# Head sums by a block-diagonal matmul, a later shared expert, scatter in bursts, four row buffers, scores taken by pairs of heads

## The chip, the cores and the metric

One Trainium2 chip, one of its cores. The metric is the device time of one execution of the program in microseconds; the kernel before was run three times and once more under the profiler.

## The reference, cut to what matters

Four layers work one after the other on x of 8 batches x 512 tokens x 256 features, each on a layer norm of x and added to it.

```python
x = x + L0_attn(layernorm(x))   # "mixer": 16 heads of 16, gated linear recurrence, then an MLP
x = x + L0_ffn(layernorm(x))    # "experts": top 2 of 8 experts and one shared expert
x = x + L1_attn(layernorm(x))   # "delta": gated delta rule, 8 heads
x = x + L1_ffn(layernorm(x))    # "select": attention over the 256 tokens with the largest gate

# mixer
q = q * rsqrt(mean(q * q over the 16 features of a head) + eps)
y = sigmoid(g) * (q * memory) + (1 - sigmoid(g)) * v
# experts
_, idx = top_k(softmax(xt @ gate_w.T) + gate_b, 2)
routed = sum over e of comb[e] * (swiglu((xt @ w1 + b1) * (xt @ w3 + b3)) @ w2 + b2)
shared = swiglu((xt @ sw1 + sb1) * (xt @ sw3 + sb3)) @ sw2 + sb2
# select, 16 heads of 16, 256 selected tokens
attn = softmax(einsum('bqhd,bkhd->bhqk', q, k) / 4)
```

All of it is float32. The change touches the mixer, the experts and the select layer; the delta layer is as before.

## The kernel before, in words

The four layers are four stages, one after the other, each with a program written by hand for every engine: TensorE (`block.tensor`), ScalarE (`block.scalar`), VectorE (`block.vector`), GpSimd (`block.gpsimd`), and SyncE (`block.sync`), which issues the DMAs. The order on an engine is the order in which the functions are called; semaphores join the engines. There is no scheduler. Stage boundaries are at about 516, 1745 and 3325 us.

**Mixer** (lines 76 to 424). Step b of a loop over 9 works on batch b in its first half (norm, projection, recurrence, gate, output projection) and on batch a = b - 1 in its second half (second norm, MLP). TensorE's order in a step is `turn_h`, `project` parts 0 to 5, `turn_h2`, `project` parts 6 to 9, `sum_heads`, `widen(a)` (L227), `spread_heads` (L197, L201), `narrow(a)` (L236), `project_out(b)` (L208). The norm of q: `sum_heads` (L189) multiplies the squares of q by a 128x16 matrix of ones into 16 sums for each token; `head_norm` on VectorE (L381, then the twelve lines of `rsqrt`, L65 to L70) takes the inverse root of tiles of 128x64; `spread_heads` turns them (L197), ScalarE copies the turned tile (L313), and a matmul of 16 rows (L201) spreads them over the 256 features in PSUM, where `mix` (L388 to L393) multiplies them in. VectorE's order in a step is `second_norm(a)`, `states(b)`, `layer_norm(b + 1)`, `head_norm(b)`, `mix(b)`, `finish(a)`. So `project_out(b)` waits for `mix(b)`, and TensorE has `widen` and `narrow` of batch a to do meanwhile. In step 0 there is no batch a.

**Experts** (lines 427 to 1240). For each of the 8 batches the router runs a chain over the engines: norm, transposes (L689), logits (L696), softmax and top 2 on VectorE (`route`), transposes of the weights (L703), bias (L709), accumulate (L1017). The shared expert works `LAG` = 2 batches behind (`up`, L725; `down`, L735): its units are placed between the router's. The last two batches of the shared expert come behind the loop. Once all 8 batches are routed, VectorE works out each row's place, and GpSimd scatters the 64 tiles of 128 rows to DRAM (`xs_d`, L672), sorted by expert, while TensorE does the shared expert's last batches. Then 71 blocks of 128 rows follow: for block j the queue of SyncE loads weights into one of `SLOTS` = 3 buffers and rows into one of 3 buffers `xb` (L622), TensorE turns the rows (`turn_block`, L769), does `up_block` (L781) and `down_block` (L793), VectorE scales the result (L1125) and GpSimd scatters it (L676). A row buffer is free when that scatter has landed, since its indices lie in it.

**Select** (lines 1909 to 2325). Step b prepares batch b and attends for batch a = b - 1. For each of 4 groups n of four heads: `scores` (L2018), row maxima on VectorE in two halves of two heads (`maxima`, L2254), transposes of the maxima (L2028), added to q (L2259), `scores_turned` (L2035), exponentials on ScalarE in two halves (L2182), `values` (L2046). A head has 17 rows of the array at partitions 32i, so the four heads of a group lie in different rows of it. Both score functions fill the same PSUM banks 0 to 3, one for each head; `scores(n)` waits until both halves of the exponentials of group n - 1 have been read.

```python
        else:
            pe.wait_ge(s["ex"], a * PAIRS + 2 * n)
        for j in range(ST_):
            for i in range(QUAD):
                m = pe.matmul(ps[:, i, j * SEL:(j + 1) * SEL], ...)
```

## Time and profile before

| | us |
|---|---|
| median of three runs | 3875.96 |
| lowest and highest | 3862.33, 3881.23 |
| the profiled execution, its own time | 3874.07 |
| its span, first to last instruction | 3872.3 |
| TensorE busy in the span | 3290.6 (85%) |
| VectorE busy | 2310.2 (60%) |
| ScalarE busy | 1363.6 (35%) |
| mean granted clock of TensorE | 0.862 of full |

How to read it: one matmul of the program in float32 leaves two records for the matmul and two for the weight load. TensorE's clock is granted at two levels, 2.4 GHz (1.00) and 1.2 GHz (0.50). Ends of matmuls are modelled, so the starts are what counts.

### The profile page before, as it was taken

Reading aid. Unit: us, or ns where it says so; the run is one execution under the profiler, and the core shown is the slowest. Engines: PE = TensorE matmul, PEld = TensorE weight load, DVE = VectorE, ACT = ScalarE, POOL = GpSimd, SP = SyncE. Lnnn points to the kernel's source line nnn. Section 1 sums busy time; section 2 is a strip of 40 time slices with the busy share of each in tenths; the row PEclk is TensorE's granted clock in tenths of the full one; section 3 lists DMA queues with packets and bytes.
Section 4 is the critical chain, followed back from the end, with each engine's and each line's share of the span. In section 5 each row is a group of like instructions: output and inputs, shape, how many; then the busy total and the mean of one; then the engine's idle time right before and its main releaser. Section 6 shows DMA issues by size and latency. Waiting matters only on the chain. (4 is left out here: it accounts for less than half of the span.)

```text
span 3872.3 us, 52785 instructions
## 1 busy us (share of the span) xinstructions
PE 3290.6 (85%) x18826; PEld 2533.1 (65%) x18826; DVE 2310.2 (60%) x5801; ACT 1363.6 (35%) x2723; POOL 158.8 (4%) x158
## 2 busy tenths in 40 slices
PE   6999847888899999936898898989898989478777
PEld 3655534454899999913777676868686869345554
DVE  5455315544677777775585858576767673444442
ACT  2333212221344444413535344444444452123222
POOL 0000000005101001000000000000000000000000
PEclk8999968999999999967797979788888886678777
DMA  1000070003799988752101010110111100100000
GB/s 61 22 11 17 11 146 17 11 6 133 261 316 309 315 311 308 265 177 76 42 15 59 14 54 31 37 34 34 34 34 34 34 20 1 53 12 22 12 17 11
DMA packets 203842, 327.21 MB, mean 85 GB/s; under 512 B 37721, under 2 KB 157682, under 8 KB 202418
## 3 DMA queue, kind: packets, MB, share of 16 engines
q1 hardware_dynamic: 197090, 305.90, 24.0%
q0 software_dynamic: 6480, 17.77, 1.2%
q8 instruction: 160, 2.62, 0.3%
q14 instruction: 112, 0.92, 0.1%
HBM read 275.11 MB, written 48.50 MB: 84 GB/s over the span
## 5 line engine op out<-in xcount | busy, mean ns | idle before, releaser
L781 PE MATMUL ex_ps<-ex_xbT,ex_w 128*128 128x128 f32 x4544 | 532.3, 276 | 0.5 <-issue 0.5
L781 PEld LDWEIGHTS ex_ps<-ex_xbT,ex_w 128*128 128x128 f32 x4544 | 526.0, 193 | 4.5 <-issue 0.9
L910 ACT ACTIVATE ex_t<-ex_ps,ex_b 128x128 f32<-128x128 f32 x568 | 208.5, 367 | 349.9 <-PE ex_ps L781 336.6
L1392 PE MATMUL de_ps<-de_hT,de_w 128*128 128x512 f32 x640 | 306.2, 636 | 27.3 <-DMA de_w<-in_w_kqv_dram 13.8
L1392 PEld LDWEIGHTS de_ps<-de_hT,de_w 128*128 128x128 f32 x640 | 129.0, 206 | 187.8 <-issue 185.8
L725 PE MATMUL ex_ps<-ex_xT,ex_w 128*128 128x512 f32 x512 | 229.9, 605 | 14.7 <-DVE ex_gl L1022 11.4
L1022 DVE SCALAR_TENSOR_TENSOR ex_gl<-ex_ps,ex_b,ex_t 128x128 f32<-128x128 f32 (+1 forms) x316 | 123.6, 391 | 139.0 <-ACT ex_t L910 73.4
L725 PEld LDWEIGHTS ex_ps<-ex_xT,ex_w 128*128 128x128 f32 x512 | 97.2, 194 | 132.7 <-issue 112.8
L1749 DVE SCALAR_TENSOR_TENSOR de_ya<-de_kx,de_taps,de_ya 128x512 f32<-128x512 f32 x192 | 142.5, 750 | 48.7 <-ACT de_ya L1588 44.2
L1022 DVE SCALAR_TENSOR_TENSOR ex_gm<-ex_ps,ex_b,ex_t 128x128 f32<-128x128 f32 (+1 forms) x316 | 121.9, 386 | 71.6 <-ACT ex_t L883 45.2
L180 PE MATMUL mx_ps<-mx_hT,mx_w_in 128*128 128x512 f32 x320 | 142.4, 601 | 8.3 <-ACT mx_hT L267 8.3
L1749 DVE SCALAR_TENSOR_TENSOR de_ya<-de_qx,de_taps,de_ya 128x512 f32<-128x512 f32 x192 | 142.9, 751 | 8.7 <-ACT de_ya L1588 2.6
L793 PE MATMUL ex_ps<-ex_w,ex_hid 128*128 128x256 f32 x568 | 134.5, 380 | 1.8 <-DVE ex_hid L1047 1.8
L1499 PE MATMUL de_ps<-de_PQ,de_DG 64*128 64x64 f32 x512 | 113.4, 419 | 16.4 <-ACT de_PQ L1652 16.4
L1499 PEld LDWEIGHTS de_ps<-de_PQ,de_DG 64*128 64x128 f32 x512 | 110.4, 329 | 20.2 <-ACT de_PQ L1652 20.2
L236 PE MATMUL mx_ps<-mx_w_proj,mx_hid 128*128 128x256 f32 x512 | 122.4, 403 | 0.0
L236 PEld LDWEIGHTS mx_ps<-mx_w_proj,mx_hid 128*128 128x128 f32 x512 | 103.7, 204 | 21.7 <-issue 6.0
L2254 DVE TENSOR_REDUCE se_M<-se_ps 128x4 f32<-128x1024 f32 x64 | 75.4, 1220 | 67.8 <-PE se_ps L2018 67.8
L227 PE MATMUL mx_ps<-mx_h2T,mx_w_fc 128*128 128x512 f32 x256 | 114.6, 606 | 0.8 <-ACT mx_h2T L289 0.8
L2182 ACT ACTIVATE se_PT<-se_ps 128x1024 f32<-128x1024 f32 x64 | 62.0, 1021 | 148.4 <-PE se_ps L2035 148.2
L883 ACT ACTIVATE ex_t<-ex_ps,ex_b 128x512 f32<-128x512 f32 x64 | 44.0, 687 | 197.3 <-PE ex_ps L725 197.3
L180 PEld LDWEIGHTS mx_ps<-mx_hT,mx_w_in 128*128 128x128 f32 x320 | 60.3, 192 | 80.8 <-issue 66.6
(383 smaller groups left out, 6275.5 us busy)
## 6 DMA issues: line engine op xcount, KB each, us to landing
ex_w<-in_w_all_dram SPq DMA_DIRECT2D x144, 1024.0 KB, 6.6
ex_w<-in_w_all_dram SPq DMA_DIRECT2D x72, 512.0 KB, 8.6
de_w<-in_w_kqv_dram SPq DMA_DIRECT2D x80, 256.0 KB, 2.8
de_ab<-alpha_d SPq DMA_DIRECT2D x8, 2048.0 KB, 8.4
ex_xb<-ex_xs_d SPq DMA_DIRECT2D x71, 129.0 KB
ex_xs_d<-ex_blank SPq DMA_DIRECT2D x71, 128.5 KB, 7.9
ex_w<-ex_y_d SPq DMA_DIRECT2D x16, 512.0 KB, 6.1
mx_xin<-in_x_dram SPq DMA_DIRECT2D x8, 512.0 KB, 3.9
```

Of the source, the lines that this page charges most:

```text
L180: m = pe.matmul(ps[:, (n + 2) % 4, :], w_in[:, k, part * DIM + half * P:part * DIM + (half + 1) * P], hT[:, k, :], start=(k == 0), stop=(k ...
L227: m = pe.matmul(ps[:, 4 + f % 2, :], w_fc[:, k, f * P:(f + 1) * P], h2T[:, k, :], start=(k == 0), stop=(k == KT - 1))
L236: m = pe.matmul(ps[:, 6 + t // 2, t % 2 * DIM:(t % 2 + 1) * DIM], hid[:, f, t * P:(t + 1) * P], w_proj[:, f, :], start=(f == 0), stop=(f = ...
L725: m = pe.matmul(ps[:, bank, :], w[:, k, part * HID + c * P:part * HID + (c + 1) * P], xT[:, i % (LAG + 1), k, :], start=(k == 0), stop=(k ...
L781: m = pe.matmul(ps[:, n % 4, x * BLK:(x + 1) * BLK], w[:, k, part * HID + c * P:part * HID + (c + 1) * P], xbT[sx][:, k, :], start=(k == 0 ...
L793: m = pe.matmul(ps[:, 4 + sx, t * DIM:(t + 1) * DIM], hid[:, sx, c, t * P:(t + 1) * P], w2[s][:, c, :], start=(c == 0), stop=(c == HT - 1))
L910: act.activation(t1[:, n % 2, 0:BLK], ps[:, n % 4, 0:BLK], ACT.Identity, bias=b13[s][:, 0, n:n + 1]).then_inc(t1_ready, 1)
L1022: dve.scalar_tensor_tensor(out=out[:, 0:width], in0=in0, scalar=b3[:, 1, n:n + 1], in1=t1[:, n % 2, 0:width], op0=ALU.add, op1=ALU.mult).t ...
L1392: m = pe.matmul(ps[:, n % 2, :], w[:, g % SLOTS, k, n % 2 * P:(n % 2 + 1) * P], hT[:, k, :], start=(k == 0), stop=(k == KT - 1))
L1499: m = pe.matmul(ps[:, 2 + c % 2, hd * HALF:(hd + 1) * HALF], DG[0:HALF, c, hd, :], X11[0:HALF, c % 2, hd, :], start=True, stop=True, skip_ ...
L1749: m = dve.scalar_tensor_tensor(out=ya[:, n % 3, :], in0=xp(n)[:, i:i + SEQ], scalar=taps[:, col_of(n), i:i + 1], in1=ya[:, n % 3, :], op0= ...
L2254: dve.tensor_reduce(M[:, n, :, at].rearrange("p j i -> p i j"), ps[:, 2 * half:2 * half + 2, :].rearrange("p i (j n) -> p i j n", n=SEL), ...
```

## The change

**Mixer.** `head_sum` (256x16) and `head_spread` (16x256) give way to one constant `head_block`, 128x128, with blocks of ones of 16x16. `sum_heads` is now two matmuls of 128x512, with that matrix as weights; each feature's row gets the sum of its head. `spread_heads`, the copy on ScalarE and the copy's tile are gone. `head_norm` now works on tiles of 128x1024 (`rq`, `qv`, `tq`), and `mix` reads `rq` from SBUF.

**Experts.** `LAG` is 3. GpSimd waits for all scatters so far to land before the 9th, 17th and 25th of each round of 32. There are `XROWS` = 4 row buffers. Eight small tiles now share memory with `gs` and `gl`.

**Select.** `scores` and `scores_turned` take heads 0 and 1 of both column halves first, then heads 2 and 3; `scores` waits for one half of the exponentials before each pair.

```diff
-        head_sum = sb("head_sum", [P, KT, HEADS])
-        head_spread = sb("head_spread", [HEADS, DIM])
+        head_block = sb("head_block", [P, P])
-        rq, qv, tq = (sb(n, [P, TT * HEADS]) for n in ("rq", "qv", "tq"))
+        rq, qv, tq = (sb(n, [P, KT, SEQ]) for n in ("rq", "qv", "tq"))
...
             def sum_heads(b):
                 pe.wait_ge(s["q2"], KT * b + KT)
-                pe.wait_ge(s["proj_out"], b * PARTS + 7)
-                for t in range(TT):
-                    for k in range(KT):
-                        m = pe.matmul(ps[:, 0, t * HEADS:(t + 1) * HEADS], q2[:, k, t * P:(t + 1) * P],
-                                      head_sum[:, k, :], start=(k == 0), stop=(k == KT - 1))
+                pe.wait_ge(s["proj_out"], b * PARTS + 8)
+                for k in range(KT):
+                    m = pe.matmul(ps[:, k, :], head_block[:, :], q2[:, k, :], start=True, stop=True)
                 m.then_inc(s["qs"], 1)
-
-            def spread_heads(b):
-                pe.wait_ge(s["proj_out"], b * PARTS + PARTS)
-                pe.wait_ge(s["rq"], b + 1)
-                for t in range(TT):
-                    m = pe.transpose(ps[0:HEADS, 1, t * P:(t + 1) * P], rq[:, t * HEADS:(t + 1) * HEADS], ident[:, :])
-                m.then_inc(s["rqTp"], 1)
-                pe.wait_ge(s["rqT"], b + 1)
-                for k in range(KT):
-                    m = pe.matmul(ps[:, 2 + k, :], head_spread[:, k * P:(k + 1) * P], rqT[:, :], start=True, stop=True)
-                m.then_inc(s["rb"], 1)
...
                 if b is not None:
-                    act.wait_ge(s["rqTp"], b + 1)
-                    act.activation(rqT[:, :], ps[0:HEADS, 1, :], ACT.Copy).then_inc(s["rqT"], 1)
...
-                qnorm(dve.tensor_scalar(qv[:, :], ps[:, 0, 0:TT * HEADS], 1.0 / HDIM, Q_EPS, ALU.mult, ALU.add))
-                rsqrt(dve, qnorm, rq[:, :], qv[:, :], tq[:, :]).then_inc(s["rq"], 1)
+                qnorm(dve.tensor_scalar(qv[:, :, :], ps[:, 0:2, :], 1.0 / HDIM, Q_EPS, ALU.mult, ALU.add))
+                qnorm(rsqrt(dve, qnorm, rq[:, :, :], qv[:, :, :], tq[:, :, :]))
...
-                dve.wait_ge(s["rb"], b + 1)
-                gated(dve.tensor_tensor(y[:, :, :], ch[Q][:, :, :], ps[:, 2:4, :], ALU.mult))
+                gated(dve.tensor_tensor(y[:, :, :], ch[Q][:, :, :], rq[:, :, :], ALU.mult))
...
-    LAG = 2
+    LAG = 3
+    BURST = 8
+    XROWS = 4
-        xb = [sb(f"xb{s}", [P, BT, RW]) for s in range(SLOTS)]
+        xb = [sb(f"xb{s}", [P, BT, RW]) for s in range(XROWS)]
...
-            sp.dma_start(xb[2][:, :, :], rows(xs_d, 2)).then_inc(xb_loaded[2], 16)
+            for j in range(2, XROWS):
+                sp.dma_start(xb[j][:, :, :], rows(xs_d, j)).then_inc(xb_loaded[j], 16)
 
             for j in range(NB - SLOTS):
                 sp.wait_ge(down_ready, BATCH + j + 1)
                 load_block(j + SLOTS, j % SLOTS)
-                sp.wait_ge(y_stored[j % 2], 16 * (j // 2 + 1))
-                sp.dma_start(xb[j % SLOTS][:, :, :], rows(xs_d, j + SLOTS)).then_inc(xb_loaded[j % SLOTS], 16)
+                if j + XROWS < NB:
+                    sp.wait_ge(y_stored[j % 2], 16 * (j // 2 + 1))
+                    sp.dma_start(xb[j % XROWS][:, :, :], rows(xs_d, j + XROWS)).then_inc(xb_loaded[j % XROWS], 16)
...
                 for n in range(NT):
+                    if n and n % BURST == 0:
+                        pool.wait_ge(scattered, 16 * (r * NT + n))
                     pool.indirect_dma_start(xs_d, bass.IndirectOffsetOnAxis(pos[:, r, n:n + 1], 0), h[:, n, :], None).then_inc(scattered, 16)
...
-                else:
-                    pe.wait_ge(s["ex"], a * PAIRS + 2 * n)
-                for j in range(ST_):
-                    for i in range(QUAD):
-                        m = pe.matmul(ps[:, i, j * SEL:(j + 1) * SEL], qT[rows(i), a % 2, n, j * P:(j + 1) * P], kT[rows(i), a % 2, n, :],
-                                      start=True, stop=True, skip_group_check=True)
-                        if j == ST_ - 1 and i % 2:
-                            m.then_inc(s["sp"], 1)
+                for half in (0, 1):
+                    if n:
+                        pe.wait_ge(s["ex"], a * PAIRS + 2 * n - 1 + half)
+                    for j in range(ST_):
+                        for i in (2 * half, 2 * half + 1):
+                            m = pe.matmul(ps[:, i, j * SEL:(j + 1) * SEL], qT[rows(i), a % 2, n, j * P:(j + 1) * P], kT[rows(i), a % 2, n, :],
+                                          start=True, stop=True, skip_group_check=True)
+                    m.then_inc(s["sp"], 1)
```

`scores_turned` is changed in the same way, without a wait.

How it moves instructions on TensorE in the mixer, step 3 of the loop (matmuls as the program issues them, written, read, shape, count). Before:

```order
L180 MATMUL mx_ps<-mx_hT,mx_w_in 128x512 x8
L189 MATMUL mx_ps<-mx_head_sum,mx_q 128x16 x8
L227 MATMUL mx_ps<-mx_h2T,mx_w_fc 128x512 x16
L197 MATMUL mx_ps<-mx_ident,mx_rq 16x128 x4
L201 MATMUL mx_ps<-mx_rqT,mx_head_spread 128x512 x2
L236 MATMUL mx_ps<-mx_w_proj,mx_hid 128x256 x32
L208 MATMUL mx_ps<-mx_w_out,mx_y 128x256 x8
```

And with the change:

```order
L177 MATMUL mx_ps<-mx_hT,mx_w_in 128x512 x8
L185 MATMUL mx_ps<-mx_q,mx_head_block 128x512 x2
L211 MATMUL mx_ps<-mx_h2T,mx_w_fc 128x512 x16
L220 MATMUL mx_ps<-mx_w_proj,mx_hid 128x256 x32
L192 MATMUL mx_ps<-mx_w_out,mx_y 128x256 x8
```

The four transposes and the two matmuls between the MLP's two halves are gone; the eight small matmuls ahead of it became two large ones.

On VectorE at the same place, the beginning of `head_norm`, with the change:

```order
L360 TENSOR_SCALAR mx_qv<-mx_ps 128x1024
L65 TENSOR_SCALAR mx_tq<-mx_qv 128x1024
L66 TENSOR_SCALAR mx_rq<-mx_tq 128x1024
L68 SCALAR_TENSOR_TENSOR mx_tq<-mx_rq 128x1024
L69 TENSOR_TENSOR mx_tq<-mx_tq,mx_qv 128x1024
L70 SCALAR_TENSOR_TENSOR mx_rq<-mx_tq,mx_rq 128x1024
L68 SCALAR_TENSOR_TENSOR mx_tq<-mx_rq 128x1024
```

L68 to L70 come three times, as before, and `mix` follows; every tile of the head norm has 1024 columns where it had 64.

On TensorE where the router's loop over the batches ends and the blocks begin, before:

```order
L735 MATMUL ex_ps<-ex_w_2,ex_hid 128x256 x16
L755 MATMUL ex_ps<-ex_both,ex_lower 128x256 x2
L725 MATMUL ex_ps<-ex_xT,ex_w_2 128x512 x32
L735 MATMUL ex_ps<-ex_w_2,ex_hid 128x256 x16
L725 MATMUL ex_ps<-ex_xT,ex_w_2 128x512 x32
L735 MATMUL ex_ps<-ex_w_2,ex_hid 128x256 x16
L769 MATMUL ex_ps<-ex_ident,ex_xb 128x128 x2
```

And with the change:

```order
L721 MATMUL ex_ps<-ex_w_2,ex_hid 128x256 x16
L741 MATMUL ex_ps<-ex_both,ex_lower 128x256 x2
L711 MATMUL ex_ps<-ex_xT,ex_w_2 128x512 x32
L721 MATMUL ex_ps<-ex_w_2,ex_hid 128x256 x16
L711 MATMUL ex_ps<-ex_xT,ex_w_2 128x512 x32
L721 MATMUL ex_ps<-ex_w_2,ex_hid 128x256 x16
L711 MATMUL ex_ps<-ex_xT,ex_w_2 128x512 x32
L721 MATMUL ex_ps<-ex_w_2,ex_hid 128x256 x16
L755 MATMUL ex_ps<-ex_ident,ex_xb 128x128 x2
```

One more batch of the shared expert (32 and 16 matmuls) stands behind the prefix sums (L755, now L741), which start the placing and the scatter; ahead of them one fewer stands among the router's batches.

## Rows read from the trace of the kernel before

**Rows 1.** Stretch; its us, busy of PE, PEld, DVE, ACT, POOL; granted clock; DMA.
```profile
0.00:516.00 516.00, 458.68 (x1536) 278.90 (x1536) 248.72 (x690) 150.72 (x279) 19.00 (x12) 0.94 0.07 24
...
980.00:1650.00 670.00, 655.78 (x5253) 633.79 (x5252) 506.18 (x1775) 302.67 (x925) 68.08 (x71) 1.00 0.86 300
...
3325.00:3872.00 547.00, 402.55 (x2543) 266.59 (x2541) 221.32 (x545) 140.03 (x166) 1.94 (x3) 0.76 0.07 22
```

**Rows 2.** Timeline of TensorE, mixer step 3: start, us, operation, idle before it.
```profile
203.21 13.98 PE L227 MATMUL mx_ps<-mx_h2T,mx_w_fc 128*128 128x512 f32 x32
217.03 0.60 PE L197 MATMUL mx_ps<-mx_ident,mx_rq 128*16 128x128 f32 x4
218.34 1.99 PE L201 MATMUL mx_ps<-mx_rqT,mx_head_spread 16*128 16x512 f32 x4 [0.72 <-ACT mx_rqT L313]
220.26 15.71 PE L236 MATMUL mx_ps<-mx_w_proj,mx_hid 128*128 128x256 f32 x64
235.81 3.62 PE L208 MATMUL mx_ps<-mx_w_out,mx_y 128*128 128x256 f32 x16
```

**Rows 3.** Stretches of that step: us, busy PE, granted clock, DMA.
```profile
217.00:220.20 3.20, 2.48 (x9) 1.00 0.02 5
220.20:223.60 3.40, 3.40 (x9) 0.50 0.00 0
```

**Rows 4.** Timeline of VectorE: mixer step 3, and L362 of step 4.
```profile
209.04 0.21 DVE L381 TENSOR_SCALAR mx_qv<-mx_ps 128x64 f32<-128x64 f32 x1
...
220.37 1.22 DVE L388 TENSOR_TENSOR mx_y<-mx_ch,mx_ps 128x1024 f32<-128x1024 f32 x1 [8.32 <-PE mx_ps L201]
221.63 1.23 DVE L389 TENSOR_TENSOR mx_y<-mx_y,mx_mem 128x1024 f32<-128x1024 f32 x1
...
246.41 0.68 DVE L362 TENSOR_SCALAR mx_ch<-mx_ch 128x1024 f32<-128x1024 f32 x1
```

**Rows 5.** Timeline of VectorE, mixer step 0: the first line of `mix`.
```profile
54.74 1.22 DVE L388 TENSOR_TENSOR mx_y<-mx_ch,mx_ps 128x1024 f32<-128x1024 f32 x1 [5.65 <-PE mx_ps L201]
```

**Rows 6.** Timeline of TensorE, experts, from the first routed batch to the first block.
```profile
530.43 1.94 PE L689 MATMUL ex_ps<-ex_ident,ex_h 128*128 128x128 f32 x8 [18.98 <-DVE ex_h L979]
...
547.78 1.94 PE L689 MATMUL ex_ps<-ex_ident,ex_h 128*128 128x128 f32 x8 [1.41 <-DVE ex_acc L1017]
...
594.58 1.94 PE L689 MATMUL ex_ps<-ex_ident,ex_h 128*128 128x128 f32 x8 [30.86 <-DVE ex_acc L1017]
...
879.73 1.03 PE L755 MATMUL ex_ps<-ex_both,ex_lower 128*128 128x256 f32 x4
...
955.20 9.96 PE L735 MATMUL ex_ps<-ex_w,ex_hid 128*128 128x256 f32 x32 [3.53 <-DVE ex_hid L1047]
979.38 0.66 PE L769 MATMUL ex_ps<-ex_ident,ex_xb 128*128 128x128 f32 x2 [14.22 <-DMA ex_xb<-ex_xs_d]
980.56 7.60 PE L781 MATMUL ex_ps<-ex_xbT,ex_w 128*128 128x128 f32 x48 [0.52 <-issue]
```

**Rows 7.** Timeline of GpSimd: the first scatter, and the pause between the rounds.
```profile
891.14 1.20 POOL L672 DMA_INDIRECT ex_xs_d<-ex_h,ex_pos  x1 [416.41 <-DVE ex_h L1106]
...
933.74 0.25 POOL L668 COPY ex_h<-ex_dest 128x32 int32<-128x32 int32 x1 [1.78 <-DMA ex_xs_d<-ex_h,ex_pos]
```

**Rows 8.** Line L769 from 985 to 1655 us: count, ns, first and last start.
```profile
L769 PE MATMUL ex_ps<-ex_ident,ex_xb x140: 272/273/332, 988.0 to 1630.9; 128*128 128x128 f32 x140
its engine sat idle before it (us, times) until:
  DMA ex_xb<-ex_xs_d: 20.5, 55
```

**Rows 9.** Timeline of TensorE, blocks: the third block's turning.
```profile
997.09 0.38 PE L769 MATMUL ex_ps<-ex_ident,ex_xb 128*128 128x128 f32 x2
```

**Rows 10.** Timeline of TensorE, select, one step.
```profile
3564.46 3.72 PE L2130 MATMUL se_ps<-se_o,se_pselT 128*128 128x256 f32 x16 [0.69 <-ACT se_o L2217]
3568.11 1.15 PE L2018 MATMUL se_ps<-se_kT,se_qT 17*128 17x256 f32 x16
...
3579.89 2.09 PE L2018 MATMUL se_ps<-se_kT,se_qT 17*128 17x256 f32 x16 [2.27 <-ACT se_PT L2182]
...
3601.92 1.15 PE L2018 MATMUL se_ps<-se_kT,se_qT 17*128 17x256 f32 x16 [1.02 <-ACT se_PT L2182]
```

More of the change, by code:

```diff
@@ L117, in stage_mixer @@
         y = sb("y", [P, KT, SEQ])
-        rqT = sb("rqT", [HEADS, SEQ])
         hid = sb("hid", [P, FT, SEQ])
@@ L133, in stage_mixer @@
         x_sem = (s["x0"], s["x1"], s["x2"])
-        W_IN_LOADS, W_LOADS = 3, 6
+        W_IN_LOADS, W_LOADS = 3, 5
         block = ctx.enter_context(nc.Block())
@@ L145, in _ @@
             sp.dma_start(xin[:, 1, :, :], tok(x_in, 1)).then_inc(s["x1"], 16)
-            for dst, src in [(head_sum[:, :, :], io["head_sum"].rearrange("(k p) n -> p k n", p=P)),
-                             (head_spread[:, :], io["head_spread"]), (n2[:, :], io["norm2_w"]),
+            for dst, src in [(head_block[:, :], io["head_block"]), (n2[:, :], io["norm2_w"]),
                              (w_out[:, :, :], io["out_projT"].rearrange("(k p) n -> p k n", p=P)),
@@ L251, in _ @@
                     widen(a)
-                if b is not None:
-                    spread_heads(b)
                 if a is not None:
@@ L310, in _ @@
                     hidden(a)
-                if b is not None:
-                    act.wait_ge(s["rqTp"], b + 1)
-                    act.activation(rqT[:, :], ps[0:HEADS, 1, :], ACT.Copy).then_inc(s["rqT"], 1)
         @block.gpsimd
@@ L329, in _ @@
             memory = Chain(dve, s["dv_mem"], 7)
-            qnorm = Chain(dve, s["dv_q"], 11)
+            qnorm = Chain(dve, s["dv_q"], 12)
             gated = Chain(dve, s["dv_y"], 4)
@@ L530, in stage_experts @@
         pr = gm
-        pa, zb, aa, ea, eb, ln, g, al, sqr, poly = (sb(n, [P, TH, H]) for n in ("pa", "zb", "aa", "ea", "eb", "ln", "g", "al", "sqr", "poly"))
+        g, al = (sb(n, [P, TH, H]) for n in ("g", "al"))
+        pa, zb, aa, ea = (gs[:, i * TH * H:(i + 1) * TH * H].rearrange("p (a h) -> p a h", h=H) for i in range(4))
+        eb, ln, sqr, poly = (gl[:, i * TH * H:(i + 1) * TH * H].rearrange("p (a h) -> p a h", h=H) for i in range(4))
         bg = sb("bg", [P, 2, HB, 2, TT, H])
@@ L547, in stage_experts @@
         w_loaded = [sem(f"w_loaded{s}") for s in range(SLOTS)]
-        xb_loaded = [sem(f"xb_loaded{s}") for s in range(SLOTS)]
+        xb_loaded = [sem(f"xb_loaded{s}") for s in range(XROWS)]
         up_ready, t1_ready, g_ready, prod_ready, sg_ready, hid_ready = (
@@ L763, in turn_block @@
             def turn_block(j, s, sx):
-                pe.wait_ge(xb_loaded[s], 16 * (j // SLOTS + 1))
+                pe.wait_ge(xb_loaded[s], 16 * (j // XROWS + 1))
                 if j >= 2:
@@ L803, in _ @@
                 if j + 1 < NB:
-                    turn_block(j + 1, (j + 1) % SLOTS, (j + 1) % 2)
+                    turn_block(j + 1, (j + 1) % XROWS, (j + 1) % 2)
                 up_block(j, j % SLOTS, j % 2, 6, NU)
@@ L1124, in down_block @@
                     dve.wait_ge(y_stored[sx], 16 * (j // 2))
-                dve.tensor_scalar(yb[sx][:, 0, :], ps[:, 4 + sx, 0:DIM], xb[j % SLOTS][:, 0, WEIGHT:WEIGHT + 1], None, ALU.mult).then_inc(yb_ready, 1)
+                dve.tensor_scalar(yb[sx][:, 0, :], ps[:, 4 + sx, 0:DIM], xb[j % XROWS][:, 0, WEIGHT:WEIGHT + 1], None, ALU.mult).then_inc(yb_ready, 1)
             for j in range(NB):
@@ L2032, in scores_turned @@
                 pe.wait_ge(s["q2"], a * NQ + n + 1)
-                for kt_ in range(ST_):
-                    for i in range(QUAD):
-                        m = pe.matmul(ps[:, i, kt_ * SEL:(kt_ + 1) * SEL], kT[rows(i), a % 2, n, kt_ * P:(kt_ + 1) * P], q2[rows(i), n, :],
-                                      start=True, stop=True, skip_group_check=True)
-                        if kt_ == ST_ - 1 and i % 2:
-                            m.then_inc(s["stp"], 1)
+                for half in (0, 1):
+                    for kt_ in range(ST_):
+                        for i in (2 * half, 2 * half + 1):
+                            m = pe.matmul(ps[:, i, kt_ * SEL:(kt_ + 1) * SEL], kT[rows(i), a % 2, n, kt_ * P:(kt_ + 1) * P], q2[rows(i), n, :],
+                                          start=True, stop=True, skip_group_check=True)
+                    m.then_inc(s["stp"], 1)
             def values(a, n):
@@ L2355, in shape_constants @@
     f = np.float32
-    head_sum = np.zeros((DIM, 16), f)
-    head_sum[np.arange(DIM), np.arange(DIM) // 16] = 1
+    head_block = np.kron(np.eye(8, dtype=f), np.ones((16, 16), f))
     row, col = np.arange(P)[:, None], np.arange(P)[None, :]
@@ L2375, in shape_constants @@
     krow[::32] = -1
-    return dict(ident=ident, head_sum=head_sum, head_spread=head_sum.T, iota8=rows(8), masks=masks,
+    return dict(ident=ident, head_block=head_block, iota8=rows(8), masks=masks,
                 keep128=keep128, ident4=np.broadcast_to(ident[:, None, :], (P, 4, P)), ones=np.ones((P, 1), f),
```

6 lines of the change are left out of this document (3 added, 3 removed).

## The prediction

> **What bounds the kernel now.** I read the busy time by stage first, then the timelines of TensorE, VectorE and GpSimd at the places that the change touches. TensorE is busy for 459 of 516 us in the mixer, 656 of 670 in the blocks and 403 of 547 in the select stage [rows 1]. In the mixer and the blocks nothing else is near it (VectorE 249 and 506 us), so there only what TensorE runs or waits for counts. The select stage is a chain over three engines, and TensorE's clock there is 0.76 of full.
>
> **Mixer, TensorE's side.** In a step with both batches the MLP's first half starts at 203.21 and `spread_heads` at 217.03; the second half starts at 220.26 [rows 2]. Without `spread_heads` it would start at about 217.03, since ScalarE's last tile of the first half is not needed by the first matmuls. That gives 3.2 us in each of 7 such steps (1 to 7): **-22.6**. `sum_heads` costs the same as before: 2 matmuls of 128x512 are 4 records, and 32 such records took 13.98 us [rows 2], so 1.75 us, where the 16 small records took 1.85 (an estimate from the next starts).
>
> Behind the spread the granted clock falls to 0.50 for 3.4 us, from 220.2 to 223.6, while before it was 1.00; TensorE had idled 0.72 us and run matmuls of 16 rows [rows 2, 3]. Half of 3.4 us is 1.7 us of work lost. The dip stands at the same place in six of the seven steps. I expect it to go with what stands before it, since the rest of the step holds 1.00: **-10.2**, at least 0 if it moves elsewhere.
>
> **Mixer, VectorE's side.** `head_norm` grows from 64 to 1024 columns. Prices: an operation of two tiles on 1024 columns 1.23 us and 1.26 from start to start, one that reads PSUM 1.22, a tensor with scalars in SBUF 0.68 [rows 4]. So 1.26 for the first line, 2 x 0.71 for the two integer lines (no such row has 1024 columns in integers; 0.71 is from L362, and the upper bound is 1.26), and 9 x 1.26: 14.0 us. It starts at 209.04 as now [rows 4], since VectorE comes to it no earlier, ends at 223.1, and `mix` (5 x 1.26) ends at 229.4. `project_out` follows the second half of the MLP: 217.03 plus 15.5 less the dip's 1.7 is 230.9. The chain is hidden with 1.5 us to spare; with integer lines at 1.26 still with 0.4 us. So nothing in seven steps. `finish` comes after `mix` on VectorE and waits for the end of the same MLP half, so it is not late either.
>
> In step 0 there is no MLP to hide it. There `mix` began at 54.74 after a wait of 5.65 us [rows 5]; now it begins 14.0 us after the head norm's start instead of 8.7 us, so **+5.4**. Mixer: -22.6 - 10.2 + 5.4 = **-27.4 us**, between -12 (the dips stay, step 0 costs more) and -30.
>
> **Experts, `LAG` 3.** The first routed batch takes 547.78 - 530.43 = 17.35 us without a shared batch beside it; six with one take (879.73 - 594.58) / 6 = 47.5 each; the two shared batches behind take (965.2 - 880.8) / 2, about 42.2 each [rows 6]. The change makes three alone, five double, three behind. The prefix sums come at 594.58 + 17.35 + 5 x 47.5 = 849.4, 30.3 us earlier. Placing keeps its 11.4 us (891.14 - 879.73 [rows 6, 7]), so the scatter starts at 860.8. It took 88.2 us to the first turned block [rows 6, 7]. Six more waits for landing: the one pause that exists cost 1.78 us where other scatters start 0.3 us after the last, so 1.5 each, 9 us, bounded by 0 and 6 us each (36). Rows are there at about 958, and by 985 at the worst. The shared expert ends at 965.2 - 30.3 + 42.2 = 977.1. So the wait of 14.22 us is gone, and the first turning starts at about 977 instead of 979.4, and its matmuls follow without the 0.5 us: **-3**. The first block ran cold (48 records in 7.60 us [rows 6], against 9.09 us for a block's 64 up-records and all the rest): **-2**. Bounds: +6 if all burst waits reach 6 us, -8.
>
> **Experts, four row buffers.** From the second to the last turning there are 69 blocks in 642.9 us, 9.32 each; one without a wait takes 997.09 - 988.0 = 9.09 [rows 8, 9]. PE and PEld together waited 55 times for a row block, 20.5 us in all [rows 8]. With a block more of lead those go. What is left is 9.15 or so, so 69 x 0.17 = **-11.5**, between -4 and -16. The queue of SyncE waits for the same scatter as now and comes to the next weights no later.
>
> **Select.** Two effects. The half wait lets a group's first pair start while ScalarE still reads the second: TensorE waited 2.27 and 1.02 us there [rows 10], and up to 1 us of each can go. Against it stands overlap. 16 records of 256 columns over the full array took 3.72 us, 16 records of the four heads 1.15 us (warm) and 2.09 us (cold) [rows 10]: heads run beside each other, and each head's matmul holds its rows for 2 x 0.215 us. By pairs the order is 0, 1, 0, 1, 2, 3, 2, 3. If a matmul whose rows are taken holds up those behind it, this takes three such turns instead of two: +0.43 us a group warm, +0.86 cold. The first pair is ready as early as before, and VectorE's maxima of a half (1.2 us) hide the second. I followed one step through: groups 1 and 2 pay 0.86 in the turned scores and in the next scores, less what starts earlier; the wait ahead of group 3 takes in some; group 3 pays 0.86 before a stretch with no idle time. Net +1.06 us a step, 7 steps: **+7.4**.
>
> **Sum.** -27.4 - 5 - 11.5 + 7.4 = -36.5 us, from 3874.07 to 3837.6 in the profiled execution. The median is 1.9 us above it: **3839 us**.
>
> **The rivals.**
>
> *Heads are dispatched apart.* If a taken row group does not hold up the next pair, nothing is lost, and every step gains about 1.1 us at group 1 and 1.0 at groups 2 and 3, 2.3 us in all: -17 instead of +7. Time 3815. For it: the first records of all four heads start together although each head has two.
>
> *Strict order by record.* If each of a matmul's two records blocks, the pairs make eight turns where four were: +0.85 us a group warm, +1.7 cold. Two of three such delays reach the end, some +28 us for the stage: -16 in all, 3860. The Trainium skill ("TensorE: Matmul & The Clock Gate", The mechanism) says that matmuls of different row groups overlap while their start order stays that of the program. That rule speaks against this order of heads; by it one of the two cases with loss holds.
>
> *The dips stay*, or appear elsewhere in the mixer's step: 3849. *The experts give nothing*, as the burst waits eat the lead or weights become what blocks wait for: 3856.
>
> *Slower: the score functions become the bound.* Price of the strict case with the clock down: 64 groups of scores x 1.7 us = 109 us at most, with no idle time that takes it in. Against the gains of 44 us this gives 3941 at the end. It turns the sign once a group loses over 0.7 us net, 44 / 64. Against it: TensorE waits 2.27 and 1.02 us ahead of score groups, and half of the groups run warm.
>
> *The change doesn't do what it says*: the half waits don't start earlier because the engine is busy with `values`; that is in the forecast for group 2.
>
> **How the numbers follow.** Half a percent, 19 us, is about what a measurement of this kernel can tell from no change: 3857 to 3895. Forecast 0.38, heads apart 0.22, dips stay 0.11, strict order 0.13, experts nothing 0.10 (half of it under 3857), slower 0.06. Faster: 0.38 + 0.22 + 0.11 + 0.05 = 0.76; same 0.18; slower 0.06. The range reaches from a little under the heads-apart case to the strict one: 3808 to 3862; it leaves out about 0.04 below and 0.14 above.
>
> **What would show it.** Mixer: the second MLP half starts within 0.2 us of the first one's end, the clock is 1.00 behind it, `project_out` waits for nothing, twelve lines of 128x1024 last 14 us. Experts: first turning at about 949 us, with no DMA wait, pauses of under 2 us in the scatter, a block every 9.1 us. Select: the 16 records of a score group take 1.6 us warm, not 1.15 or 2.0. The prediction is wrong if `project_out` waits for VectorE in every step, or if the select stage moves by more than 20 us.

## The result, and the profile after

The changed kernel takes 3805.00 us (median of 9 runs, 3797.93 to 3807.42), the kernel before 3873.61 beside it (10 runs, 3861.82 to 3888.36): ratio 0.9823, 95% interval 0.9807 to 0.9838, so 68.6 us less. The range of the prediction reached down to 3808; the time lies below it. The profiled execution of the changed kernel took 3799.77 us, its span 3798.0.

Marks in the two traces tell where the time went (us from the start of the span; a mark is the start or end of the named record):

| mark | before | after | difference | gained up to here since the last mark |
|---|---|---|---|---|
| end of the mixer's last MLP half | 511.4 | 482.3 | -29.1 | 29.1 |
| prefix sums (router done) | 879.7 | 817.0 | -62.7 | 33.6 |
| first turning of a row block | 979.4 | 942.1 | -37.3 | -25.4 |
| last turning | 1630.9 | 1577.3 | -53.6 | 16.3 |
| select stage, first matmul | 3351.7 | 3298.7 | -53.0 | -0.6 |
| select stage, last matmul | 3867.2 | 3792.9 | -74.3 | 21.3 |

So the mixer gave 29.1 us, the experts 8.2 + 16.3 = 24.5, the select stage 21.3.

The windows by stage of the changed kernel, columns as in [rows 1] (us, busy PE, PEld, DVE, ACT, POOL, granted clock, DMA share, GB/s); each window ends where its stage's work does:

```profile
0.00:487.00 487.00, 424.31 (x1376) 254.84 (x1376) 336.75 (x691) 146.93 (x271) 19.04 (x12) 0.96 0.08 26
942.00:1597.00 655.00, 646.57 (x5256) 630.90 (x5254) 504.07 (x1776) 301.95 (x925) 68.30 (x71) 1.00 0.87 307
3272.00:3795.00 523.00, 409.39 (x2540) 277.27 (x2539) 221.29 (x545) 140.08 (x166) 1.94 (x3) 0.77 0.07 22
```

VectorE does 88 us more in the mixer (336.75 against 248.72), in a stage that is 29 us shorter. Mixer step 3, TensorE's timeline and then VectorE's [rows 2, 4]:

```profile
213.69 13.98 PE L220 MATMUL mx_ps<-mx_w_proj,mx_hid 128*128 128x256 f32 x64
227.51 3.62 PE L192 MATMUL mx_ps<-mx_w_out,mx_y 128*128 128x256 f32 x16
230.96 1.04 PE L166 MATMUL mx_ps<-mx_ident,mx_h 128*128 128x128 f32 x8
```

```profile
205.78 1.22 DVE L360 TENSOR_SCALAR mx_qv<-mx_ps 128x1024 f32<-128x1024 f32 x1
207.03 0.69 DVE L65 TENSOR_SCALAR mx_tq<-mx_qv 128x1024 int32<-128x1024 int32 x1
...
219.83 1.23 DVE L366 TENSOR_TENSOR mx_y<-mx_ch,mx_rq 128x1024 f32<-128x1024 f32 x1
...
224.87 1.23 DVE L371 TENSOR_TENSOR mx_y<-mx_y,mx_ch 128x1024 f32<-128x1024 f32 x1
```

The MLP's second half lasts 13.98 us in every step, where six of the seven took 15.55 to 15.77 [rows 2]; from one start of it to the next it is 52.8 us instead of 57.7 to 57.9 (56.4 once, where the dip is missing). The head norm's twelve lines take 219.83 - 205.78 = 14.05 us. VectorE hands over y at 226.10, TensorE comes for it at 227.51: hidden, with 1.4 us to spare.

Experts, TensorE's timeline [rows 6], and one line of GpSimd's from inside the scatter [rows 7]:

```profile
772.43 1.04 PE L675 MATMUL ex_ps<-ex_ident,ex_h 128*128 128x128 f32 x8
817.00 1.03 PE L741 MATMUL ex_ps<-ex_both,ex_lower 128*128 128x256 f32 x4
...
942.13 0.38 PE L755 MATMUL ex_ps<-ex_ident,ex_xb 128*128 128x128 f32 x2
943.03 5.60 PE L767 MATMUL ex_ps<-ex_xbT,ex_w 128*128 128x128 f32 x48 [0.52 <-issue]
948.46 0.38 PE L755 MATMUL ex_ps<-ex_ident,ex_xb 128*128 128x128 f32 x2
```

```profile
842.51 0.96 POOL L658 DMA_INDIRECT ex_xs_d<-ex_h,ex_pos  x1 [3.49 <-DMA ex_xs_d<-ex_h,ex_pos]
```

No DMA wait stands at 942.13 any more, and the first block's 48 records take 5.60 us, not 7.60. The six burst waits are 3.49 us once and 1.7 to 2.1 elsewhere. The turnings of all later blocks, from 945 us on [rows 8]: no line of waits for a row block is left, where there were 20.5 us.

```profile
L755 PE MATMUL ex_ps<-ex_ident,ex_xb x140: 272/273/273, 948.5 to 1577.3; 128*128 128x128 f32 x140
```

The select stage, one step of TensorE's timeline [rows 10]: L2005 is `scores`, L2022 `scores_turned`, L2014 the turning of the maxima.

```profile
3501.06 3.72 PE L2116 MATMUL se_ps<-se_o,se_pselT 128*128 128x256 f32 x16 [0.69 <-ACT se_o L2203]
3504.71 1.16 PE L2005 MATMUL se_ps<-se_kT,se_qT 17*128 17x256 f32 x16
...
3513.98 2.87 PE L2005 MATMUL se_ps<-se_kT,se_qT 17*128 17x256 f32 x16 [1.35 <-ACT se_PT L2168]
3518.45 0.69 PE L2014 MATMUL se_ps<-se_ident,se_M 128*128 128x128 f32 x2 [1.60 <-DVE se_M L2240]
...
3534.35 2.05 PE L2005 MATMUL se_ps<-se_kT,se_qT 17*128 17x256 f32 x16
3537.94 0.44 PE L2014 MATMUL se_ps<-se_ident,se_M 128*128 128x128 f32 x2 [0.96 <-DVE se_M L2240]
...
3559.08 3.72 PE L2116 MATMUL se_ps<-se_o,se_pselT 128*128 128x256 f32 x16 [0.69 <-ACT se_o L2203]
```

A warm group of scores takes 1.16 us in the order 0, 1, 0, 1, 2, 3, 2, 3, and took 1.15 in the order 0, 1, 2, 3. The waits ahead of groups 1 and 3 were 2.27 and 1.02 us and are 1.35 and none. A cold or interrupted group now looks longer (2.87, 2.05), because its first pair starts early and its second pair waits for its own half: a longer group from an earlier start is not a slower one. This step lasts 58.0 us (3501.06 to 3559.08), and the others 57.9 or 58.0, the first 57.1; before, the step shown lasted 62.0 us (3564.46 to 3626.49) and the seven between 59.4 and 62.0.

### The profile page after: what moved, and what is told of

Read it like the earlier page. It is cut to its first block and busy times, and to the rows that moved or that the text cites. A ratio compares the mean times of both kernels' runs of the same rounds, so it can differ in the third digit from the quotient of the medians.

```text
span 3798.0 us, 52445 instructions
## 1 busy us (share of the span) xinstructions
PE 3256.9 (86%) x18666; PEld 2520.5 (66%) x18666; DVE 2395.3 (63%) x5801; ACT 1356.8 (36%) x2713; POOL 160.7 (4%) x158
## 5 line engine op out<-in xcount | busy, mean ns | idle before, releaser
L1485 PE MATMUL de_ps<-de_PQ,de_DG 64*128 64x64 f32 x512 | 113.4, 419 | 16.2 <-ACT de_PQ L1638 16.2
L1033 DVE TENSOR_TENSOR ex_hid<-ex_gl,ex_gs 128x128 f32<-128x128 f32 (+1 forms) x316 | 105.1, 333 | 11.2 <-DVE ex_gl L1030 0.2
L1030 DVE SCALAR_TENSOR_TENSOR ex_gl<-ex_gl,ex_gm 128x128 f32<-128x128 f32 (+1 forms) x316 | 105.2, 333 | 11.1 <-DVE ex_gl L1028 0.2
L220 PE MATMUL mx_ps<-mx_w_proj,mx_hid 128*128 128x256 f32 x512 | 111.8, 379 | 0.0
L779 PEld LDWEIGHTS ex_ps<-ex_w,ex_hid 128*128 128x128 f32 x568 | 102.5, 190 | 12.9 <-DVE ex_hid L1033 1.9
```

The costliest lines, as they stand in the source:

```text
L220: m = pe.matmul(ps[:, 6 + t // 2, t % 2 * DIM:(t % 2 + 1) * DIM], hid[:, f, t * P:(t + 1) * P], w_proj[:, f, :], start=(f == 0), stop=(f = ...
L779: m = pe.matmul(ps[:, 4 + sx, t * DIM:(t + 1) * DIM], hid[:, sx, c, t * P:(t + 1) * P], w2[s][:, c, :], start=(c == 0), stop=(c == HT - 1))
L1030: link2(dve.scalar_tensor_tensor(out=gl[:, 0:width], in0=gl[:, 0:width], scalar=1.0, in1=gm[:, 0:width], op0=ALU.add, op1=ALU.mult))
L1485: m = pe.matmul(ps[:, 2 + c % 2, hd * HALF:(hd + 1) * HALF], DG[0:HALF, c, hd, :], X11[0:HALF, c % 2, hd, :], start=True, stop=True, skip_ ...
```

## The experiments

Each ratio is against runs of the kernel before on the same chip. The first eight kernels are the kernel before with one part of the change.

### The three parts alone, and the order of the pairs alone

Mixer's part (`m_only`), experts' part (`x_only`) and select part (`s_only`) are the diffs shown above, cut by stage. `s_order` is the select part with this edit:

```diff
+                if n:
+                    pe.wait_ge(s["ex"], a * PAIRS + 2 * n)
                 for half in (0, 1):
-                    if n:
-                        pe.wait_ge(s["ex"], a * PAIRS + 2 * n - 1 + half)
```

> The kernel before with the mixer's part of the change alone (block-diagonal head sums, no spreading). Theory: the parts do not depend on each other, so this takes off what the marks in the trace of the changed kernel say, 29.1 us up to the mixer's last matmul (511.4 to 482.3), and nothing behind it: ratio 0.9925. The prediction had 27.4. Rival: the mixer's gain is partly lost behind it (the experts' stage starts on transfers that are late), then under 20 us, ratio over 0.995.

> The kernel before with the experts' part alone (LAG 3, bursts, four row buffers). Theory: from the marks, 24.5 us less (first turning 8.2 earlier, the blocks 16.3 shorter), ratio 0.9937. The prediction's terms: 16.5 us less, ratio 0.9957. Rival, the experts give nothing because the burst waits eat the lead: within 4 us of before.

> The kernel before with the select stage's part alone (paired scores, a wait for each half). Theory, heads of different row groups are dispatched apart, so the order of pairs costs nothing and the half waits gain: 21.3 us less, ratio 0.9945. The prediction's rule (a matmul whose rows are taken holds up those behind): 7.4 us more, 1.0019. Strict order by record: 28 us more, 1.0072.

> As the kernel with the select part alone, but TensorE waits for both halves ahead of the first pair, as before: the order of pairs alone. Heads dispatched apart: within 4 us of before (0.999 to 1.001), 16 score records in 1.16 us warm. The prediction's rule: 0.43 us a group warm and 0.86 cold, 64 groups, two thirds of it on the path, some 25 us more (1.006). Strict order by record: twice that. If it is itself 10 us or more faster than before, the order and not the half wait made the gain.

| kernel | median, us | ratio (95%) | in the trace |
|---|---|---|---|
| m_only | 3844.36 | 0.9933 (0.9917 to 0.9949) | mixer ends at 482.3, blocks 652.4 |
| x_only | 3854.70 | 0.9954 (0.9937 to 0.9970) | first turning 3.8 earlier, blocks 633.8 |
| s_only | 3855.43 | 0.9959 (0.9944 to 0.9974) | select, first to last matmul, 494.7 |
| s_order | 3876.68 | 1.0022 (1.0012 to 1.0031) | select 515.7 |

The mixer's 29.1 us are there again to a tenth; the median of `m_only` lies 26.5 us lower. `x_only` was expected at 24.5 us less and gives 16.2: its trace has 21.5 up to the last turning, but the delta layer, whose code is as before, takes 1570.4 us in it for 1565.6. `s_only` was expected at 21.3 less and gives 15.5. The three medians lie 26.5, 16.2 and 15.5 us under 3870.88, 58 in all, and the whole change gives 68.6; each of the three has an interval of some 6 us to either side, so whether the parts help each other by more than that is not told by these runs.

In `s_order` the stage takes 515.7 us, before 515.5. So the order of pairs costs nothing there and gains nothing; the stage's gain comes from the wait for each half. The median of `s_order` is 5.8 us over that of before, outside the 4 us expected; the interval ends at 12 us, under the 25 of the prediction's rule. None of it stands in the select stage of its trace against that of before, but the unchanged select stage has two lengths: 515.5 in the profile of before and within 0.2 of it in `x_only`, `x_lag`, `x_rows`, `m_idle` and `m_both`, and 506.6 to 506.8 in `m_only`, `x_burst`, `m_small` and `m_turn`. With half waits it was 494.2 to 494.8 in all five profiles. So the half waits save 12 or 21 us according to which of the two they replace, and the median of `s_only`, 15.5 us, lies between.

The stage from its first to its last matmul in before, `m_only`, `s_order` and `s_only` (us, busy PE, granted clock, DMA share, GB/s):

```profile
3351.70:3867.20 515.50, 399.34 (x2528) 0.77 0.04 13
3326.30:3832.90 506.60, 389.37 (x2528) 0.79 0.04 13
3353.50:3869.20 515.70, 400.44 (x2528) 0.76 0.04 13
3353.90:3848.60 494.70, 407.19 (x2528) 0.78 0.04 13
```

TensorE's time without work is 116.2 us in before and 117.2 in `m_only`: the two lengths differ in busy time, 10 us, at clocks of 0.77 and 0.79. So some 9 of the 21.3 us are clock that unchanged code has in some profiles and not in others. `m_only` and `s_only` are alike in it, with 216.1 and 216.8 us at the lower level. Between these two the half waits take 29.7 us off the time without work, and 17.8 of them come back as busy time, since a group whose second pair waits counts as busy meanwhile: 12 us in all. What picks the clock was not tried.

### Head by head

`s_heads` keeps the half waits and issues the two matmuls of a head behind each other, 0, 0, 1, 1, 2, 2, 3, 3, in both score functions:

```diff
-                    for j in range(ST_):
-                        for i in (2 * half, 2 * half + 1):
+                    for i in (2 * half, 2 * half + 1):
+                        for j in range(ST_):
```

> The kernel before with the select part, half waits kept, but the four matmuls of a pair in the order 0, 0, 1, 1, 2, 2, 3, 3 instead of 0, 1, 0, 1, 2, 3, 2, 3. Theory 1, the start order is free between row groups: the select stage lasts 494 to 496 us as with pairs, 16 records in 1.16 us warm, ratio 0.995. Theory 2, TensorE looks one record ahead only, so that pairs just fit: two records of one head behind each other hold up the next head, +0.2 to 0.6 us a group warm, 64 groups of each kind, the stage 505 to 530 us, ratio 0.999 to 1.004.

3853.47 us, ratio 0.9956 (0.9939 to 0.9972), the stage 494.7 us. TensorE's timeline, the first group of a step:

```profile
3558.39 1.17 PE L2019 MATMUL se_ps<-se_kT,se_qT 17*128 17x256 f32 x16
```

The sixteen starts of one warm group, in us from its first, from the records of the trace:

```text
before   0 .01 .01 .02   .32 .33 .33 .34   .54 .54 .55 .56   .75 .76 .76 .77
s_order  0 .01 .03 .03   .32 .33 .35 .35   .54 .54 .56 .57   .75 .76 .78 .79
s_heads  0 .01 .03 .04   .32 .33 .35 .36   .54 .55 .56 .58   .75 .77 .78 .79
```

Four streams, in which the second record follows the first by 0.32 us and the others by 0.21 or so, with each of the three orders of issue. The records don't name their row groups, but two things tie them to the streams. Where the second pair had to wait, in the group at 3704.10 us of `s_heads`, the eight records of the first pair start in twos, at 0, 0.32, 0.54 and 0.75 us. And in a whole group of `s_heads` the record that raises the semaphore for head 1, the eighth in the program, is the fourteenth to start. Theory 1 holds: a matmul whose rows are taken doesn't hold up the next head's, even when four records of one head (two matmuls) stand in front.

### The experts' three edits apart

`x_lag` has LAG 3 with three buffers and no bursts, `x_rows` four buffers with LAG 2 and no bursts, `x_burst` bursts with LAG 2 and three buffers. All three also have the eight small tiles in shared memory. The edit that takes the bursts away, there and in `a_noburst` (the changed kernel without them):

```diff
-                    if n and n % BURST == 0:
-                        pool.wait_ge(scattered, 16 * (r * NT + n))
```

> The kernel before with LAG 3 alone (three row buffers, no bursts). Theory: the prefix sums come 29 us earlier, the shared expert behind them takes over the end of the scatter, the first turning comes at 971 to 976 instead of 979.4, the blocks keep their 651 us: 4 to 8 us less, ratio 0.998 to 0.999. Rival: the lead is what makes rows of the first blocks land in time, and the blocks shorten too, by 3 us and more.

> The kernel before with four row buffers alone (LAG 2, no bursts). Theory: the lead of a block is what shortens the blocks: first turning at 979 us as before, first to last turning 634 instead of 651.5 us, 17 us less, ratio 0.9955. The prediction's term: 11.5 us. Rival, the waits for rows move to the weights' queue, which SyncE shares: under 8 us.

> The kernel before with the scatter in bursts of eight alone (LAG 2, three row buffers). Theory: the bursts lengthen the scatter by 12.8 us (84.5 to 97.3 in the changed kernel, where its end is covered), and here its end is waited for, so the first turning comes 12 to 13 us later and the kernel is 12 us slower, ratio 1.003. Rival: the length of the scatter in the changed kernel came from what runs beside it, and the bursts cost the 9 us forecast or less, or gain in what runs beside them (TensorE's waits for weights): within 5 us of before.

> The changed kernel without the burst waits. Theory: the scatter takes 84 to 88 us again instead of 97.3, ends at 914 instead of 926, and nothing waits for its end, as the first turning comes 16 us behind it: within 2 us of the changed kernel. Rival 1: the bursts keep the scatter from holding up the shared expert's weights and rows, without them the first turning is 5 us later or more. Rival 2: rows of the first blocks are still on their way at the turnings, and without the burst waits the start of the blocks is some us earlier.

| kernel | median, us | ratio (95%) | scatter | prefix sums to first turning | blocks, first to last turning |
|---|---|---|---|---|---|
| before | 3871.74 | | 84.5 | 99.7 | 651.5 |
| x_lag | 3866.68 | 0.9987 (0.9977 to 0.9997) | 86.1 | 125.2 | 646.2 |
| x_rows | 3852.16 | 0.9952 (0.9937 to 0.9968) | 85.1 | 100.4 | 635.9 |
| x_burst | 3881.70 | 1.0023 (1.0012 to 1.0035) | 96.3 | 111.5 | 653.7 |
| after | 3805.00 | 0.9823 (0.9807 to 0.9838) | 97.3 | 125.1 | 635.2 |
| a_noburst | 3800.52 | 0.9822 (0.9804 to 0.9839) | 85.3 | 125.1 | 634.5 |

With LAG 2 the first turning waits for the scatter's end, so the bursts' 11.8 us come out at the end of the kernel (median 10.0 us more). With LAG 3 it waits for three batches of the shared expert, 125.1 or 125.2 us, and the same waits cost nothing, and gain nothing: the ratio without bursts is the same, and the median 4.5 us lower, inside the interval. In `x_lag` the prefix sums come 32.0 us earlier and the first turning 6.5. Its blocks are 5.3 us shorter; 2.3 of that are the first block, which runs warm (from first to second turning 6.3 us, as in all five kernels with LAG 3, instead of 8.0 to 9.5 in those with LAG 2). The other 3 us are not shown to come from the lead: blocks of unchanged code took 648.3 to 654.0 us in nine profiles, and `m_both`, with LAG 2, has nearly as few waits for rows as `x_lag`. So whether its rival was right on the blocks stays open. Line of `x_lag` from 985 to 1655 us, the waits in that line of `m_both` (from 982 us), then the line of `x_rows`:

```profile
L775 PE MATMUL ex_ps<-ex_ident,ex_xb x138: 272/273/332, 988.3 to 1619.1; 128*128 128x128 f32 x138
its engine sat idle before it (us, times) until:
  DMA ex_xb<-ex_xs_d: 14.4, 44
```

```profile
  DMA ex_xb<-ex_xs_d: 16.3, 44
```

```profile
L775 PE MATMUL ex_ps<-ex_ident,ex_xb x140: 272/273/273, 988.6 to 1616.2; 128*128 128x128 f32 x140
```

`x_rows` has no such wait, and its 69 blocks from second to last take (1616.2 - 988.6) / 69 = 9.10 us each; at 635.9 us its blocks lie 12 us or more under all those of unchanged code.

### What brought the clock down in the mixer

All four start from the mixer's part alone. Between the MLP's halves `m_small` adds two matmuls of 16 rows (four records, no wait); `m_idle` adds a wait; `m_both` the wait and then the matmuls; `m_turn` the whole old sequence (four transposes to 16 rows, ScalarE's copy, the two matmuls) on data that no one reads. The diff is that of `m_both`; `m_idle` has its wait alone, `m_small` its call alone.

```diff
                 if a is not None:
                     widen(a)
+                    if b is not None:
+                        pe.wait_ge(s["hid"], a * FT + FT)
+                if b is not None:
+                    small(b)
                 if a is not None:
                     narrow(a)
...
+            def small(b):
+                pe.wait_ge(s["proj_out"], b * PARTS + PARTS)
+                for k in range(KT):
+                    pe.matmul(ps[:, 2 + k, :], w_in[0:HEADS, 0, k * P:(k + 1) * P], hT[0:HEADS, 0, :], start=True, stop=True)
```

> The mixer's part alone, and between the MLP's halves two matmuls of 16 rows by 512 columns more (four records, results overwritten unread), without any wait for ScalarE. Theory A, matmuls of few rows bring the clock down: 1.0 us a step for the matmuls and 1.7 for a dip of 3.4 us at half clock behind them in most steps, 15 to 19 us more than the mixer's part alone. Theory B, the idle time brought it down: no dip, 7 us more.

> The mixer's part alone, and the second half of the MLP waits for ScalarE's last tile of the first half: 0.7 to 0.9 us of idle TensorE a step, no other work. Theory B, the idle time brought the clock down: a dip of 3.4 us at half clock behind it in most steps, 5 + 10 = 15 us or more over the mixer's part alone. Theory A, the small matmuls did: no dip, 5 to 6 us.

> The mixer's part alone, with both additions of the two runs before: the wait for ScalarE's last tile, then two matmuls of 16 rows, overwritten unread. Idle time plus few rows together bring the clock down: a dip at half clock behind them, and the mixer's end 10 us or more behind the sum of the two separate additions (482.3 + 7.6 + 14.4 = 504.3), so at 514 or later. If not, 504 to 505 with the clock at 1.00, and the dip needs something else that stood in the old kernel, the transposes of 16 columns or the 16 narrow matmuls of the head sums.

> The mixer's part alone, with the whole old sequence between the MLP's halves put back on unused data: four transposes to 16 rows, ScalarE's copy, two matmuls of 16 rows (overwritten unread); only the head sums stay in their new form. If that sequence makes the dip: half clock for 3.4 us behind it in most steps, mixer's end at 482.3 + 7 x 3.2 + 10 = 515. If the narrow matmuls of the old head sums had a part in it: no dip, mixer's end at 505.

| kernel | between the halves | MLP second halves of 15.6 to 15.8 us, of 7 | mixer ends at | ratio (95%) |
|---|---|---|---|---|
| m_only | nothing | 0 | 482.3 | 0.9933 |
| m_idle | 0.69 us idle | 0 | 489.9 | 0.9936 (0.9919 to 0.9954) |
| m_small | four records of 16 rows | 0 | 496.7 | 0.9958 (0.9941 to 0.9974) |
| m_both | both | 4 | 509.8 | 0.9999 (0.9984 to 1.0014) |
| m_turn | the old sequence | 6 | 515.1 | 1.0013 (0.9998 to 1.0027) |
| before | the old sequence | 6 | 511.4 | |

TensorE's timeline of `m_idle`, of `m_small` and of `m_both`, then the clock of `m_both` (us, busy PE, granted clock, DMA share, GB/s) behind its matmuls of 16 rows:

```profile
217.15 14.08 PE L220 MATMUL mx_ps<-mx_w_proj,mx_hid 128*128 128x256 f32 x64 [0.69 <-ACT mx_hid L278]
```

```profile
218.17 1.98 PE L191 MATMUL mx_ps<-mx_hT,mx_w_in 16*128 16x512 f32 x4
220.08 14.08 PE L225 MATMUL mx_ps<-mx_w_proj,mx_hid 128*128 128x256 f32 x64
```

```profile
222.34 1.98 PE L191 MATMUL mx_ps<-mx_hT,mx_w_in 16*128 16x512 f32 x4 [0.69 <-ACT mx_hid L285]
224.25 15.77 PE L225 MATMUL mx_ps<-mx_w_proj,mx_hid 128*128 128x256 f32 x64
```

```profile
224.20:225.20 1.00, 1.00 (x5) 0.99 0.00 0
225.20:228.60 3.40, 3.40 (x9) 0.50 0.00 0
```

Neither the idle time nor the few rows brought the clock down alone, in seven steps of one profile each; together they did, in four steps of seven. The expectation for `m_both` (514 or later) was too high by the other three. The old sequence, with the new head sums beside it, brings down six, as before, and ends at 515.1 for an expected 515: the dips belong to the spreading. The count varies by itself: the unchanged mixer shows six dips in before, `x_only`, `x_lag`, `x_rows` and `s_heads` and seven in `s_only`, `s_order` and `x_burst`, so what the transposes add to `m_both` is not told.

Two prices in the expectations were too low. `m_small` adds 14.4 us, close to the 15 to 19 of Theory A and twice the 7 of Theory B, but without a dip: four records of 16 rows take 1.98 us, not 1.0, so its time alone would have named the wrong theory. `m_idle` adds 7.6 us for 5 to 6, 1.1 us a step of which 0.69 are the wait.

### A try at step 0

TensorE waits 26.89 us for y in step 0. `a_step0` is the changed kernel with VectorE doing the head norm and `mix` of batch 0 ahead of `layer_norm(1)`:

```diff
+                    if b == 0:
+                        head_norm(b), mix(b)
                     if b + 1 < BATCH:
                         layer_norm(b + 1)
-                    head_norm(b), mix(b)
+                    if b:
+                        head_norm(b), mix(b)
```

> The changed kernel with VectorE's order turned round in the mixer's step 0: the head norm and the mixing of batch 0 ahead of the layer norm of batch 1. Theory: the head norm starts at 40 instead of 46.6 us, the output projection 9 us earlier; then TensorE waits for the layer norm of batch 1, which ends at 67, and turns it 5.5 us earlier than now: 5 us less than the changed kernel. Rival: the layer norm's delay and the second norm's behind it eat it, 0 to 1 us.

3806.06 us, ratio 0.9830 (0.9814 to 0.9846), no gain. TensorE's timeline of it, then of the changed kernel:

```profile
60.20 5.41 PE L192 MATMUL mx_ps<-mx_w_out,mx_y 128*128 128x256 f32 x16 [20.48 <-DVE mx_y L371]
69.68 1.25 PE L166 MATMUL mx_ps<-mx_ident,mx_h 128*128 128x128 f32 x8 [4.07 <-DVE mx_h L334]
71.71 13.33 PE L177 MATMUL mx_ps<-mx_hT,mx_w_in 128*128 128x512 f32 x24 [0.78 <-ACT mx_hT L249]
84.88 1.04 PE L202 MATMUL mx_ps<-mx_ident,mx_h 128*128 128x128 f32 x8
```

```profile
66.96 5.71 PE L192 MATMUL mx_ps<-mx_w_out,mx_y 128*128 128x256 f32 x16 [26.89 <-DVE mx_y L371]
72.50 1.04 PE L166 MATMUL mx_ps<-mx_ident,mx_h 128*128 128x128 f32 x8
74.46 10.57 PE L177 MATMUL mx_ps<-mx_hT,mx_w_in 128*128 128x512 f32 x24 [0.92 <-ACT mx_hT L249]
84.86 1.04 PE L202 MATMUL mx_ps<-mx_ident,mx_h 128*128 128x128 f32 x8
```

The projection of batch 1 starts 2.75 us earlier, not 5.5, since the layer norm ends at 69.6. Then its 24 records take 13.33 us instead of 10.57: behind the 4.07 us of idle time the clock falls and is 0.50 from 70.5 to 77.3 us, where it is 1.00 from 71.0 us on in the changed kernel (columns as above).

```profile
63.70:70.50 6.80, 2.73 (x16) 1.00 0.00 0
70.50:77.30 6.80, 6.02 (x10) 0.50 0.24 80
```

Both kernels come to 84.9 us together. The rival's 0 to 1 us is what came out, but through the clock, which neither theory named.

## Why the prediction was wrong

It said 3839; 3805 was measured. On the profiled executions the sum had -36.5 us, and the traces show -74.3. Its own sign of being wrong came true: the select stage moved by more than 20 us in the trace, and a warm group of scores takes 1.16 us, not 1.6.

**The mixer was right.** -27.4 forecast, -29.1 measured. A step with a dip is 4.9 to 5.1 us shorter, 3.2 or so of spreading and 1.7 of the dip, and the one without 3.6. In step 0 `mix` comes 5.9 us later (60.64 for 54.74) for the +5.4 forecast. The dip's size (1.7 us) and its going with the spreading are confirmed by `m_turn`. VectorE's chain is 14.05 us for 14.0 and hidden with 1.4 us to spare for 1.5, and `project_out` waits for nothing. The prediction named two things ahead of the dip, idle time and matmuls of 16 rows, without choosing; `m_both` shows that it takes both.

**LAG 3: -5 forecast (-3 to the first turning, -2 for the first block), -8.8 measured in `x_lag` (-6.5 and -2.3).** The prefix sums came as worked out (849.4 forecast with the old mixer, 850.4 in `x_only`, 847.7 in `x_lag`). The three shared batches behind took 125.1 us where 977.1 - 849.4 = 127.7 was forecast, as a batch was priced at 42.2 us and the one in the middle takes 39.8 (861.4 to 901.2). The burst waits added 12 us to the scatter for a forecast 9, hidden as forecast. With the mixer's own gain the first turning was to come at 949 and came at 942.1.

**Four row buffers: -11.5 forecast, -15.6 measured** in `x_rows`. The mechanism held, every row wait is gone; the term was sized with 9.15 us a block, and the blocks run at 9.10. With 9.32 - 9.10 the same product is 69 x 0.22 = 15. The two terms are too small by the marks; the median of `x_only`, 16.2 us less, is what they forecast together (16.5), with an interval of 6 us to either side.

**The select stage is the step that failed: +7.4 forecast, -21.3 in the trace** (-15.5 by the median of `s_only`, and -12 where the stage before is the shorter one). The sum priced the order of pairs with "a matmul whose rows are taken holds up those behind it", three turns instead of two, 0.43 us a group warm. The group takes 1.16 us for 1.15, and a matmul of a free row group starts past one that waits, in pairs and head by head alike. What the half waits give was sized well: 2.27 became 1.35 and 1.02 became none, for up to 1 us each. The rival *heads are dispatched apart* had this right, with -17 for the stage (its 2.3 us in 7 steps are 16) and 3815 in all, at a chance of 0.22; it, the experts' terms, 8 us too small by the marks, and the mixer's, 1.7 too small, give the 3805. That sum fits partly by luck, since some 9 us of the 21.3 are clock that the unchanged stage has in other profiles too.

For whole matmuls the trace of before could not tell the two rules apart: in the order 0, 1, 2, 3 both give the same starts. For records it could: the first line of starts above has the first records of all four heads within 0.02 us, though each head has two, which leaves no room for *strict order by record* and speaks for the rival, as the prediction itself noted. The rule that made the change look worse was taken for the likeliest all the same, and that was a choice without evidence. The range also fell short by the text's own numbers: this rival's 3815 was never joined with the other terms' bounds (-16 for -11.5, -8 for -5, -30 for -27.4), which give 3815 - 10.1 = 3804.9.

The Trainium skill ("TensorE: Matmul & The Clock Gate", The mechanism) has matmuls of different row groups overlap while their start order stays that of the program. The overlap is there; the start order is not what `s_heads` shows. A head's second matmul starts some 0.54 us behind its first, so in the program's order head 1 could not start before 0.54 and head 3 not before 1.6 us; the sixteen records have all started by 0.79, in fours within 0.04. The measurement decides, for records of 17 rows by 256 columns in float32.

The slower case (3941) and *strict order by record* (3860) fall with the same rows. *The dips stay* and *the experts give nothing* did not happen.
